# Sine and decay tables of a state-space convolution: three batches instead of two, and one load for the first Toeplitz block

### Which function is being tuned?

```python
# x: (128, 32, 512); lengths: (128,); H = 32 heads, N = 64 modes, L = 512
mask = (arange(L) < length[:, None])
u_m = x * mask[:, None, :]
dt = exp(log_dt); A = -exp(log_A_real) + 1j * A_imag; dtA = A * dt[:, None]
Cs = Cc * (exp(dtA) - 1.0) / A
K = 2.0 * einsum('hn,hnl->hl', Cs, exp(dtA[:, :, None] * arange(L))).real
y = causal convolution of u_m with K, per head (by FFT of length 2L)
c = (y + u_m * D[:, None]) * mask[:, None, :]
# then per row of 512, W_base (512 x 512), 4 active experts of rank 8
alpha = softmax(log(domain_prior[active] + EPS) + (c @ router_W.T + router_b)[active])
out = x + c @ W_base.T + b_base + sum_e alpha_e * SCALING * (c @ A_e.T) @ B_e.T
```

### Which lines change?

The tables of heads 8 to 31 are made in two batches, 8 to 19 and 20 to 31. The second batch keeps steps 0 to 5. Its whole parts and rests move to ahead of or into step 0, and both of its sine activations to step 1 of ScalarE. The third batch is spread on VectorE over steps 3 to 9, on GpSimd over steps 4 to 6 and its two sine activations stand in step 7 of ScalarE. Its products come after step 9. So twelve steps are written out instead of six before the loop starts. The products of the late batches go to another PSUM bank (`zt_ps`), and waits for the copied K stand ahead of the transposes of steps 5 and 10. The first batch's last operations on VectorE are done for heads 0 to 3 and then for 4 to 7, and K of heads 0 to 3 is written before the mask is made. t of head 0 is one load instead of a 128-column one and a 384-column one, and the low part of its last 384 columns stands right behind that of its first 128, ahead of the fine angles of the next batch. The warming matmuls of TensorE (products of zeros) are 8 + 2 + 12 + 3 instead of 10 + 8 + 8 + 2.

```diff
...
 G = H // GH
-BATCHES = ((0, 8), (8, H))
-MIDDLE = 19
+BATCHES = ((0, 8), (8, 20), (20, H))
 ET, E, R = 16, 4, 8
...
 LORA_K = 3 * E * R + 2
-WARM_UP, FILL, EARLY = 8, 2, 10
+WARM_UP, EARLY = 3, 8
 FAR0 = 6
...
         far_ps = pick_ps[:, 0:2 * P].rearrange("p (a n) -> p a n", a=2)
-        late_k_ps = pick_ps[:, 0:(G - 2) * FINE].rearrange("p (g b) -> p g b", b=FINE)
+        late_k_ps = zt_ps[:, P:P + (G - 2) * FINE].rearrange("p (g b) -> p g b", b=FINE)
         pick_a_ps = ffn_ps[:, 0, 0, 0:J * (E * R + E)].rearrange("p (j n) -> p j n", j=J)
...
         k_done, k_ready = sem("k_done"), sem("k_ready")
-        k_stored = [sem(f"k_stored{n}") for n in range(3)]
+        k_stored = [sem(f"k_stored{n}") for n in range(4)]
         coarse_ready, late_coarse_ready = sem("coarse_ready"), sem("late_coarse_ready")
-        first_block_loaded, first_block_hi, first_block_lo = (
-            sem("first_block_loaded"), sem("first_block_hi"), sem("first_block_lo"))
+        first_block_hi, first_block_lo = sem("first_block_hi"), sem("first_block_lo")
         pick_ready, picked, pick_used = sem("pick_ready"), sem("picked"), sem("pick_used")
...
-        LOOP = (3, 15)
+        LOOP = (6, 15)
...
-            row = kpad[0:1, :]
             for g in range(2):
...
-            def store_late_k():
-                sp.wait_ge(k_ready, 3)
+            def store_late_k(n):
+                first, last = BATCHES[n]
+                sp.wait_ge(k_ready, n + 2)
                 for h in range(GH):
-                    rows = kpad[2 * GH + h::GH, P:].rearrange("g (a b) -> a g b", b=FINE)
-                    sp.dma_start(rows, k_sb[h * COARSE:(h + 1) * COARSE, 2:, :]).then_inc(k_stored[2], 16)
+                    rows = kpad[first + h:last:GH, P:].rearrange("g (a b) -> a g b", b=FINE)
+                    sp.dma_start(rows, k_sb[h * COARSE:(h + 1) * COARSE, first // GH:last // GH, :]).then_inc(k_stored[n + 1], 16)
...
             sp.wait_ge(k_stored[0], 16)
-            sp.dma_start(t_raw[:, 0, 0:P], bass.AP(row.tensor, row.offset + 1, [[1, P], [1, P]])).then_inc(
-                first_block_loaded, 16)
-            sp.dma_start(t_raw[:, 0, P:], bass.AP(row.tensor, row.offset + 1 + P, [[1, P], [1, L - P]])).then_inc(
-                t_loaded[0], 16)
+            load_t(0, 0)
             load_t(1, 1)
...
                         sp.wait_ge(k_stored[1], 16)
+                    if not inner and s == 6:
+                        sp.wait_ge(k_stored[2], 16 * GH)
                     if inner:
-                        sp.wait_ge(k_stored[2], 16 * GH)
+                        sp.wait_ge(k_stored[3], 16 * GH)
                     load_t(s + 2, p)
...
                 if not inner and s == 5:
-                    store_late_k()
+                    store_late_k(1)
+                if not inner and s == 10:
+                    store_late_k(2)
                 if here(s - 3, inner):
...
                         pool.wait_ge(pool_step, done)
-                    if first and w == 16:
-                        pool.wait_ge(first_block_lo, 1)
+                    if first == BATCHES[1][0] and w == 16:
+                        pool.wait_ge(t_lo_ready, 1)
                     by = amp[:, sides, first:last, w:w + 1].broadcast_to([P, sides.stop - sides.start, last - first, top - w - 1])
...
             done = decays(*BATCHES[1], done, (4, 8, 16))
-            pool.wait_ge(t_lo_ready, 1)
-            coarse_turns(slice(MIDDLE, H), done).then_inc(late_coarse_ready, 1)
-            done += 1
             pool.wait_ge(t_lo_ready, 2)
+            pool_done = [done]
...
                 split_t(h, p)
+                if not inner and h == 4:
+                    coarse_turns(slice(*BATCHES[2]), pool_done[0]).then_inc(late_coarse_ready, 1)
+                    pool_done[0] += 1
+                if not inner and h == 5:
+                    pool_done[0] = decays(*BATCHES[2], pool_done[0], (1, 2, 4))
+                if not inner and h == 6:
+                    pool_done[0] = decays(*BATCHES[2], pool_done[0], (8, 16))
...
             A.activation(lora_b[LORA_K - 2:LORA_K, :], b_raw[LORA_K - 2:LORA_K, :], ACT.Copy).then_inc(lora_b_hi, 1)
-            coarse_angles(BATCHES[1][0], MIDDLE - 4)
+            coarse_angles(8, 14)
             act.wait_ge(picked, 3)
             A.activation(w_hi[:, :, L:], pick_a_ps, ACT.Copy).then_inc(w_hi_ready, 1)
-            coarse_angles(MIDDLE - 4, MIDDLE)
-            act.wait_ge(first_block_loaded, 16)
+            coarse_angles(14, 16)
+            act.wait_ge(t_loaded[0], 16)
             A.activation(t_hi[:, 0, 0:P], t_raw[:, 0, 0:P], ACT.Copy).then_inc(first_block_hi, 1)
-            act.wait_ge(t_loaded[0], 16)
             A.activation(t_hi[:, 0, P:], t_raw[:, 0, P:], ACT.Copy).then_inc(t_hi_ready, 1)
+            coarse_angles(16, 18)
             split_t(1, 1, 16)
+            coarse_angles(18, 20)
...
                     split(h)
+                if not inner and s == 1:
+                    fine_sines(1)
+                    coarse_sines(1)
                 h = s - 2
...
                     split(s + 1)
+                if not inner and s == 7:
+                    fine_sines(2)
+                    coarse_sines(2)
...
                     nc.scalar.activation(c_hi[:, p], conv_ps[:, p], ACT.Copy).then_inc(c_hi_ready, 1)
-                if not inner and s == 0:
-                    fine_sines(1)
-                if not inner and s == 1:
-                    coarse_sines(1)
...
-            late = slice(*BATCHES[1])
-            def late_k_out():
-                dve.wait_ge(k_done, 3)
-                V.tensor_tensor(k_sb[:, 2:], late_k_ps, d_lag0[:, 2:], ALU.add).then_inc(k_ready, 1)
+            late, third = slice(*BATCHES[1]), slice(*BATCHES[2])
+            def late_k_out(n):
+                groups = slice(BATCHES[n][0] // GH, BATCHES[n][1] // GH)
+                dve.wait_ge(k_done, n + 2)
+                V.tensor_tensor(k_sb[:, groups], late_k_ps[:, groups.start - 2:groups.stop - 2], d_lag0[:, groups],
+                                ALU.add).then_inc(k_ready, 1)
...
             dve.wait_ge(sin_ready, 1)
-            t_f = did(fine_rotate(hs))
+            front, back = slice(0, GH), slice(GH, 2 * GH)
+            dve.wait_ge(d_loaded, 16)
+            dve.wait_ge(len_loaded, 16)
+            t_f = did(fine_rotate(front))
             dve.wait_ge(sin_ready, 2)
             dve.wait_ge(amp_c_ready, 1)
-            coarse_side(hs).then_inc(table_ready, 1)
+            coarse_side(front).then_inc(table_ready, 1)
             after(t_f)
-            t_f = did(fine_join(hs))
+            t_f = did(fine_join(front))
             after(t_f)
-            fine_side(hs).then_inc(table_ready, 1)
-            dve.wait_ge(len_loaded, 16)
+            fine_side(front).then_inc(table_ready, 1)
+            t_f = did(fine_rotate(back))
+            coarse_side(back).then_inc(table_ready, 1)
+            after(t_f)
+            t_f = did(fine_join(back))
+            dve.wait_ge(k_done, 1)
+            V.tensor_tensor(k_sb[:, 0], first_k_ps[0], d_lag0[:, 0], ALU.add).then_inc(k_ready, 1)
+            after(t_f)
+            fine_side(back).then_inc(table_ready, 1)
             V.tensor_tensor(mask[:, :, :], len_i[:, :].rearrange("p (o b) -> p o b", o=1).broadcast_to([P, J, B]),
...
                             ALU.is_gt).then_inc(mask_ready, 1)
-            dve.wait_ge(d_loaded, 16)
-            for g in range(2):
-                dve.wait_ge(k_done, g + 1)
-                V.tensor_tensor(k_sb[:, g], first_k_ps[g], d_lag0[:, g], ALU.add).then_inc(k_ready, 1)
+            dve.wait_ge(k_done, 2)
+            V.tensor_tensor(k_sb[:, 1], first_k_ps[1], d_lag0[:, 1], ALU.add).then_inc(k_ready, 1)
             dve.wait_ge(u_hi_ready, 1)
...
             V.tensor_tensor(t_lo[:, 0, 0:P], t_raw[:, 0, 0:P], t_hi[:, 0, 0:P].bitcast(f32), ALU.subtract).then_inc(first_block_lo, 1)
+            dve.wait_ge(t_hi_ready, 1)
+            V.tensor_tensor(t_lo[:, 0, P:], t_raw[:, 0, P:], t_hi[:, 0, P:].bitcast(f32), ALU.subtract).then_inc(t_lo_ready, 1)
             t_f = did(fine_turns(late))
...
             after(t_f)
-            t_f = did(fine_whole(late))
-            dve.wait_ge(t_hi_ready, 1)
-            V.tensor_tensor(t_lo[:, 0, P:], t_raw[:, 0, P:], t_hi[:, 0, P:].bitcast(f32), ALU.subtract).then_inc(t_lo_ready, 1)
-            after(t_f)
-            fine_rest(late).then_inc(ang_ready, 1)
+            table_step = [did(fine_whole(late))]
...
                         V.tensor_tensor(t_lo[:, 1], t_raw[:, 1], t_hi[:, 1].bitcast(f32), ALU.subtract).then_inc(t_lo_ready, 1)
-                    if not inner and s == 1:
-                        after(table_step[0])
-                        coarse_rest(late).then_inc(ang_ready, 1)
                     if not inner and s == 2:
...
                         fine_side(late).then_inc(table_ready, 1)
+                        table_step[0] = did(fine_turns(third))
```

(55 more changed lines are left out.)

### Where does the old version spend its time?

One profiled execution on the slowest core, in us unless ns is written; L12 is line 12 of the kernel. 1 busy time (PEld: TensorE's weight loads), 2 busy tenths in 40 slices (PEclk: granted clock), 3 DMA queues, 4 the chain that ended last, 5 costly groups with the idle time before them and its releaser, 6 DMA issues.

```text
span 196.8 us, 4605 instructions
## 1 busy us (share of the span) xinstructions
PE 183.9 (93%) x1336; PEld 174.1 (88%) x1336; DVE 140.9 (72%) x417; ACT 98.4 (50%) x293; POOL 94.0 (48%) x97
## 2 busy tenths in 40 slices
PE   0499899899999999999999999999999999999992
PEld 0368789799999999999999999999999999999981
DVE  4999997877566766667777666676666666667753
ACT  2779467455436544444445555445545544444330
POOL 5549474955244544555555555444444444555000
PEclk9999999999999999999999999999999999999999
DMA  3810484484288767675666566666666665643332
GB/s 112 308 82 14 151 263 114 127 258 153 68 270 281 242 193 218 179 219 170 219 189 199 187 213 205 194 190 202 213 213 213 207 208 184 217 145 107 108 110 107
DMA packets 21093, 35.68 MB, mean 181 GB/s; under 512 B 3498, under 2 KB 4554, under 8 KB 20956
## 3 DMA queue, kind: packets, MB, share of 16 engines
q1 hardware_dynamic: 21084, 35.57, 57.9%
HBM read 27.09 MB, written 8.47 MB: 181 GB/s over the span
## 4 chain that ended last, share of the span: by engine, by line
PE 76%; DVE 17%; ACT 2%; issue 2%; DMA 1%; DVEq 0%
PE ffn_ps L931 45%; PE conv_ps L917 23%; PE ffn_ps L950 4%; DVE w_lo L730 2%; PE zt_ps L941 2%; PE pick_ps L912 2%; DVE conv_ps L802 1%; DVE ang_c L594 1%; DMA modes<-modes_in 1%; DVE o_sb L762 1%; DVE ex_q L564 1%; ACT L498 1%; DVE sin_f L691 1%; DVE sin_f L688 1%; ACT c_hi L523 1%
## 5 line engine op out<-in xcount | busy, mean ns | idle before, releaser
L931 PE MATMUL ffn_ps<-w_hi,c_hi 128*128 128x256 f32 (+1 forms) x256 | 78.4, 306 | 0.7 <-DVE o_sb L762 0.7
L387 POOL TENSOR_TENSOR u_split<-u_raw,u_split 128x512 fp32r<-128x512 f32 x31 | 41.0, 1322 | 75.2 <-ACT u_split L440 75.2
L931 PE MATMUL ffn_ps<-w_hi,c_lo 128*128 128x256 f32 (+1 forms) x256 | 74.0, 289 | 0.0
L931 PE MATMUL ffn_ps<-w_lo,c_hi 128*128 128x256 f32 (+1 forms) x256 | 73.8, 288 | 0.0
L931 PEld LDWEIGHTS ffn_ps<-w_hi,c_hi 128*128 128x128 f32 x256 | 48.1, 188 | 1.2 <-issue 1.0
L931 PEld LDWEIGHTS ffn_ps<-w_lo,c_hi 128*128 128x128 f32 x256 | 48.4, 189 | 0.0
L931 PEld LDWEIGHTS ffn_ps<-w_hi,c_lo 128*128 128x128 f32 x256 | 48.2, 188 | 0.0
L823 DVE TENSOR_TENSOR c_lo<-conv_ps,c_hi 128x512 fp32r<-128x512 f32 x32 | 22.1, 691 | 29.4 <-ACT c_hi L523 29.4
L391 POOL TENSOR_TENSOR t_lo<-t_raw,t_hi 128x512 fp32r<-128x512 f32 x30 | 40.0, 1335 | 0.6 <-ACT t_hi L444 0.6
L917 PE MATMUL conv_ps<-u_split,t_hi 128*128 128x512 f32 (+2 forms) x196 | 38.9, 335 | 0.0
L917 PEld LDWEIGHTS conv_ps<-u_split,t_hi 128*128 128x128 f32 x196 | 31.8, 189 | 2.8
(11 more groups left out here) (140 smaller groups left out, 205.9 us busy)
## 6 DMA issues: line engine op xcount, KB each, us to landing
u_raw<-u_in SPq DMA_DIRECT2D x32, 256.0 KB, 3.4
x_sb<-x_in SPq DMA_DIRECT2D x32, 256.0 KB, 3.0
t_raw<-kpad SPq DMA_DIRECT2D x31, 256.0 KB, 3.7
out<-o_sb SPq DMA_DIRECT2D x31, 256.0 KB, 2.1
w_raw<-wt_in SPq DMA_DIRECT2D x1, 1024.0 KB, 5.5
lb<-lb_in SPq DMA_DIRECT2D x1, 256.0 KB
la<-la_in SPq DMA_DIRECT2D x1, 256.0 KB
out<-o_sb SPq DMA_DIRECT2D x2, 128.0 KB, 1.8
```

What stands on the lines that cost most here:

```text
L387: P_.tensor_tensor(u_lo[:, p], u_raw[:, p], u_hi[:, p].bitcast(f32), ALU.subtract).then_inc(u_lo_ready, 1)
L931: mm = nc.tensor.matmul(ffn_ps[:, p, bank, 0:cols.stop - cols.start], cc[:, p, j * P:(j + 1) * P], w[:, j, cols], start=(n == 0 and j == 0 ...
```

### How long did it take before?

| what | value |
|---|---|
| median of three runs | 198.57 us |
| profiled execution: time, span | 198.56 us, 196.8 us |
| TensorE matmul busy | 183.9 us (93%) |
| VectorE busy | 140.9 us (72%) |
| ScalarE busy | 98.4 us (50%) |
| GpSimd busy | 94.0 us (48%) |
| granted TensorE clock | 1.00 in every stretch |
| chain that ended last | TensorE 76%, VectorE 17%, ScalarE 2% |
| head 0: first convolution product on TensorE | starts at 21.07 us |
| TensorE busy from 120 to 180 us | 60.00 of 60 us |
| step 6: low part of z_rows written, its transpose on TensorE | 55.33 us, 56.40 us |

### Did it help?

The kernel now needs 1.3% more time.

The kernel after takes 201.44 us against 198.59 us before, a ratio of 1.0131 (95% interval 1.0110 to 1.0153): slower by 1.3%. An unaltered repeat beside the experiments took 201.31 us, ratio 1.0108 (1.0071 to 1.0145). In some executions of most of these kernels TensorE's granted clock fell for a while and the time came out 2 to 5 us longer (in the first profiled execution of the kernel after, 205.56 us, it stood at 0.50 from 15.8 to about 26 us); the ratios leave out those that came out over 1.5% long, and a median that these would move by more than 0.05 us is given without them.

What follows compares the result with a forecast made beforehand. TensorE was taken as the bound from about 38 us on, VectorE's order of work before that. 198.57 - 1.0 (start) - 0.5 (steps 2 and 3) + 0.7 (new costs) = 197.8 us, 8 times in 10 between 196.9 and 198.8.

Steps and rivals of the forecast that it cites:

- the start: Head 0's low part of t starts at once, so W's first product on TensorE comes at 25.6 instead of 26.65: gain 1.0 us.
- steps 2 and 3: TensorE's waits of 0.33 us for t_lo and 0.27 us for a residual behind VectorE table work mostly go: gain 0.5 us.
- new costs of 0.7 us: New TensorE waits: 0.2 us in step 7, 0.4 us in step 8, 0.1 us at step 10.
- The smaller operations on VectorE and GpSimd fit into their idle time: The smaller operations on both engines were to fit idle time; no cost for them in the sum.
- The table loads: Step 7's sines need ScalarE's table twice more, 1.28 us a load: TensorE waits 0.2 us in step 7, 0.4 in step 8.
- The slack of 1.1 us behind z_rows: The transpose was taken to have about 1.1 us of slack behind its z_rows (55.33 to 56.40), limiting step 7's wait.
- K ahead of the transposes: At step 10 the transpose now waits for K: a new wait of 0.1 us.
- The way to be slower that the prediction named: First convolution gains nothing, sines' table loads cost TensorE over 1 us: 199.2 us; slower by over 0.2% had chance 0.18.

### Why was the prediction wrong?

The prediction was 197.8 us, the 198.57 us of before less 1.0 us at the start and 0.5 us in steps 2 and 3, plus new costs of 0.7 us. Measured were 201.44 us, and 201.31 us in an unaltered repeat, whose profile the rows here are from. The times of steps are from one transpose of z_rows on TensorE to the next.

**The main cause.** The step that failed is "The smaller operations on VectorE and GpSimd fit into their idle time". Idle time was there, but five of these VectorE operations run beside a GpSimd operation and waited it out, at a cost of 3.7 us. Three are of the third batch (heads 20 to 31), placed right behind c_lo, where VectorE reaches them 0.04 to 0.05 us after GpSimd begins its split of u. They took 1.45 to 1.47 us instead of 0.35, and held back the residual and the next mask, which TensorE then waited for. With VectorE's program untouched and only GpSimd made to wait for these three operations, they took 0.35 us each at the same place, and the kernel took 199.40 us instead of 201.31 (1.79 us less, measured from the kernel before on each chip). With the three moved ahead of c_lo, where GpSimd is idle, it took 199.24 us. The other two are in step 0, and cost as much.

The Trainium skill, "SBUF — State Buffer", section "Who interferes with whom", says that the two engines share a pair of ports, taken whole by whoever issues first, while the other fully blocks, and that on VectorE this concerns tensor_scalar in its two-port modes and operations with two SBUF inputs. The trace agrees: the three operations began 0.04 to 0.05 us behind GpSimd's and ended 0.2 us after it, and the residual, with one input in PSUM, kept its 0.68 us beside GpSimd, also when it stood in their place.

**The start, a gain of 1.0 us at W's first product.** Right: 1.04 us, at 25.61 us. But it was counted as won for the end, and the first transpose came 0.18 us later than before. In step 0 the change sets the whole coarse angle work of heads 8 to 19 ahead of the mask of step 1, and two of its operations took 1.45 and 1.52 us beside GpSimd, where they take 0.35 and 0.56 without it. With GpSimd held back there as well the kernel took 197.47 us, 1.93 us less than with the three waits alone and 0.45% below the kernel before. So without these five overlaps the same change is a gain of 0.45%; with them it is a loss of 1.3%. That accounts for the whole miss: without them the change gains 0.98 us by the medians, where the prediction had 0.8. That these two agree is partly luck: step 3 then gains 0.6 us more than forecast, and the products made twice cost 0.24 us that the sum lacked. The start's 1.04 us and the 0.34 us won from W's first product to the transpose of step 12 come to 1.38 us; the 0.4 us between that and 0.98 stay open.

**Steps 2 and 3, a gain of 0.5 us.** The wait for the residual went, that for t_lo, GpSimd's part of the split of t, stayed at 0.25 us, and step 3 became 0.30 us shorter (6.42 to 6.12). With GpSimd held back in step 0 too it took 5.30 us, so that without the overlaps the gain is 1.12 us, over twice the 0.5.

**The table loads, 0.6 us of waits in steps 7 and 8.** Near in the sum: TensorE waited 0.20 us for step 7's z_t, as forecast, and from the transpose of step 7 to that of step 8 it lost 0.56 us in all. The slack of 1.1 us behind z_rows that the forecast used was misread: the timeline of before has that transpose at 56.24 and not 56.40, which leaves 0.9. Replacing the sines by copies of the same size, which need no table, gave 1.00 us in the kernel as changed, where step 9, with the blocked join ahead of it, became shorter as well (6.01 to 5.62 us), and 0.46 us with the join out of GpSimd's way.

**K ahead of the transposes, 0.1 us in step 10.** A wait of 0.32 us came in step 5 instead, and only because the blocked operation of step 4 had delayed step 5's mask. It is not there with GpSimd held back. Left out of the sum was that the late products are now made twice: the step with all 24 heads' products took 6.04 us before; with the three operations moved and copies for the sines the two with 12 each took 5.80 and 5.69 us, where a plain step takes 5.30 and 5.21. That is 0.98 us of added time instead of 0.74, about 0.24 us more.

The way to be slower that the prediction named, no gain in the first convolution and over 1 us for the table loads, is not what happened, and its 199.2 us lie 2.2 us below the measured time.

**Could it have been read beforehand?** Yes, the length and the place. From the timeline of the kernel before:

```profile
26.43 0.55 DVE L591 TENSOR_SCALAR sin_c<-ang_c 128x768 f32<-128x768 f32 x1
...
27.18 1.29 POOL L387 TENSOR_TENSOR u_split<-u_raw,u_split 128x512 fp32r<-128x512 f32 x1 [0.89 <-ACT u_split L440]
27.49 1.80 DVE L594 TENSOR_TENSOR ang_c<-ang_c,sin_c 128x768 f32<-128x768 f32 x1
...
46.11 0.69 DVE L823 TENSOR_TENSOR c_lo<-conv_ps,c_hi 128x512 fp32r<-128x512 f32 x1 [0.61 <-ACT c_hi L523]
46.67 1.28 POOL L387 TENSOR_TENSOR u_split<-u_raw,u_split 128x512 fp32r<-128x512 f32 x1 [2.69 <-ACT u_split L440]
46.72 0.68 DVE L762 TENSOR_TENSOR o_sb<-ffn_ps,x_sb 128x512 f32<-128x512 f32 x1
```

The coarse whole part of 768 elements took 0.55 us with GpSimd idle, and the operation after it 1.80 us beside GpSimd's split. And the place behind c_lo was taken: there GpSimd begins its split of u 0.05 us before VectorE's next operation, since both engines follow ScalarE, VectorE with c_lo behind c_hi (0.69 us) and GpSimd behind the split of u that ScalarE makes right after c_hi (0.62 us). In the kernel before only the residual stood there, which reads PSUM and keeps its 0.68 us. The prediction called the new operations smaller without asking which of them would stand beside GpSimd.

### What carries over to other kernels?

Before placing a VectorE operation with only SBUF operands in a step, look at what GpSimd does in that moment; a slot in which GpSimd is idle is worth more than idle time on VectorE. If the place can't change, let GpSimd wait for the short operation: here 0.5 us later on an engine with slack bought 1.1 us of VectorE's time three times. A gain at the start counts only as far as the next product of TensorE that has not become later.

### What did the runs show of the hardware?

The wait for GpSimd is shown as busy time of VectorE, not as idle time: VectorE's busy time rose from 140.9 to 145.2 us and fell to 141.3 us with GpSimd held back for all five operations, and none of VectorE's waits in the profile names GpSimd. Equal instructions with unlike times are the sign to look for (1.45 against 0.35 us for the same 384 elements). An operation with one operand in PSUM took 0.68 us in the same slot, 0.05 us behind GpSimd's start.
